# A Perceiver block on one core: reordered q/k weight columns, 8 KB row pieces, and a rounding moved by one step

### Which function is being tuned?

```python
def reference(x, ctx, ...):                       # x (4,256,256), ctx (4,4096,256), float32
    x = x + xattn(layernorm(x), ctx)              # softmax((h Wq.T+bq)(ctx Wk.T+bk).T / 16), then (h + attn v) Wo.T + bo
    x = x + attn(layernorm(x))                    # below
    x = x + ffn(layernorm(x))                     # phi logits, two softmaxes, 64 experts of 32 slots
    return x

def attn(h):
    q, k, v = split(h @ c_attn_w + c_attn_b, 3)   # 16 heads of 16 features: column = head*16 + feature
    scores = q k.T / 4, causal; a = softmax(scores)
    heads 0, 1, 2: a weighted by 1.6 on one third of the keys each, and normalised again
    return (a v) @ c_proj_w + c_proj_b
```

### Which lines change?

The columns of the q and k weights are rewritten on chip from head-major to feature-major order (column = feature*8 + head within a tile of 128), so that a stacked row's eight heads lie side by side in DRAM; the weights are loaded into a context buffer once that is free and eight ScalarE activations reorder and scale them in place of one that only scaled. The DRAM tensor has the half of the tokens as an outer dimension, so that eight heads of 512 tokens are one run of 8 KB where there were eight of 1 KB. The bias of q and k is loaded in 16 DMAs, in the new order. The loads of the self-attention's weights are spread: the output weights and biases go between the context's groups. At the end of the cross-attention the rounding of stage s and the taking of its rest move from the step of its projection to the next step, after that step's rounding of probabilities.

```diff
-    sp.dma_start(qk_dram[rows, :, :, tokens].rearrange("c p t -> p c t"), parts)...
+    sp.dma_start(qk_dram[rows, s // 4].rearrange("c p t -> p c t"), parts)...
         sp.dma_start(to[r * HD:(r + 1) * HD, heads_of(rows), :],
-                     qk_dram[rows, part, :, tokens].rearrange("(h i) t -> i h t", i=HD))...
+                     qk_dram[rows, s // 4, part].rearrange("(i h) t -> i h t", i=HD))...
...
+def load_input_weights(sp, to, by_head, w_in, c_attn_w):
+    weights = c_attn_w.rearrange("(j p) n -> p j n", p=P)
+    sp.dma_start(by_head, weights[:, :, 0:2 * D]).then_inc(w_in, 16)
+    sp.dma_start(to.w_qkv[:, :, 2 * D:], weights[:, :, 2 * D:]).then_inc(w_in, 16)
...
+def load_biases(sp, to, w_in, c_attn_b, c_proj_b):
+    for i in range(HD):
+        sp.dma_start(to.b_qk[i * HPH:(i + 1) * HPH, :], c_attn_b[0:2 * D].rearrange("(j h i) -> i h j", i=HD, h=HPH)[i],
...
+        w_by_head = ctx_in_sb[:, 0, :].rearrange("p (a n) -> p a n", a=DH)
...
-            with sp.Fori(1, B * NCH // SLOTS) as g:
+            with sp.Fori(1, NCH // SLOTS + 1) as g:
                 for s in range(SLOTS):
                     load(g, s)
-            load_attention_weights(sp, kept, w2_in, c_attn_w, c_attn_b, c_proj_w, c_proj_b)
+            load_output_weights(sp, kept, w2_in, c_proj_w)
+            with sp.Fori(NCH // SLOTS + 1, 2 * NCH // SLOTS + 1) as g: ...
+            load_biases(sp, kept, w2_in, c_attn_b, c_proj_b)
+            with sp.Fori(2 * NCH // SLOTS + 1, B * NCH // SLOTS) as g: ...
+            sp.wait_ge(split_g, NCH * LAST + SLOTS + 1)
+            load_input_weights(sp, kept, w_by_head, w2_in, c_attn_w)
...
                 if c == 0:                                   # ScalarE, last batch's steps
                     attended_turned(LAST - 1, pS[0])
                     act.wait_ge(w2_in, W2_IN)
-                    nc.scalar.activation(kept.w_qkv[:, :, 0:D], kept.w_qkv[:, :, 0:D], ACT.Identity, scale=ATT_SCALE)...
+                    for a in range(DH):
+                        for rows in range(2 * DH):
+                            cols = slice(rows * P, (rows + 1) * P)
+                            nc.scalar.activation(kept.w_qkv[:, a, cols].rearrange("p (i h) -> p i h", i=HD),
+                                                 w_by_head[:, a, cols].rearrange("p (h i) -> p i h", i=HD), ACT.Identity,
+                                                 scale=ATT_SCALE if rows < DH else 1.0).then_inc(wq_a, 1)
...
+                if c - 1 in QK_AT:
+                    high_part(QK_AT[c - 1])
                 if c < NCH - 2:
                     exps(LAST, c + 2)
-                if c in QK_AT:
-                    high_part(QK_AT[c])
-                if c in QK_AT:
-                    middle_part(QK_AT[c])
+                if c - 1 in QK_AT:
+                    middle_part(QK_AT[c - 1])
...
                 probs_low(LAST, c, True)                     # VectorE, last batch's steps
+                if c - 1 in QK_AT:
+                    rest_of(QK_AT[c - 1])
...
-                if c in QK_AT:
-                    rest_of(QK_AT[c])
...
-        qk_dram = nc.dram_tensor("qk_parts_dram", (2 * DH, NPART, P, B * S), BF16).ap()
+        qk_dram = nc.dram_tensor("qk_parts_dram", (2 * DH, 2, NPART, P, HALF), BF16).ap()
```

More of the change, by code:

```diff
@@ L115, in store_parts @@
 def store_parts(sp, kept, qk_dram, parts, s):
-    rows, tokens = qk_stage(s)
+    rows, _ = qk_stage(s)
     sp.wait_ge(kept.sem["low_g"], s + 1)
-    sp.dma_start(qk_dram[rows, :, :, tokens].rearrange("c p t -> p c t"), parts).then_inc(kept.sem[f"parts_out{s % 2}"], 16)
+    sp.dma_start(qk_dram[rows, s // 4].rearrange("c p t -> p c t"), parts).then_inc(kept.sem[f"parts_out{s % 2}"], 16)
 def stack_rows(sp, kept, qk_dram, q_rows, k_rows, s):
-    rows, tokens = qk_stage(s)
+    rows, _ = qk_stage(s)
     sp.wait_ge(kept.sem[f"parts_out{s % 2}"], 16 * (s // 2 + 1))
@@ L128, in stack_rows @@
         sp.dma_start(to[r * HD:(r + 1) * HD, heads_of(rows), :],
-                     qk_dram[rows, part, :, tokens].rearrange("(h i) t -> i h t", i=HD)).then_inc(kept.sem[f"rows_in{s}"], 16)
+                     qk_dram[rows, s // 4, part].rearrange("(i h) t -> i h t", i=HD)).then_inc(kept.sem[f"rows_in{s}"], 16)
 def focus_factor(dve, nc, kept, ident):
@@ L167, in key_focus, with load_output_weights @@
         nc.vector.tensor_scalar(keys, keys, kept.focus[extra, 0:1], None, ALU.add).then_inc(kept.sem["frows_v"], 1)
-def load_attention_weights(sp, to, w_in, c_attn_w, c_attn_b, c_proj_w, c_proj_b):
-    sp.dma_start(to.w_qkv[:], c_attn_w.rearrange("(j p) n -> p j n", p=P)).then_inc(w_in, 16)
+def load_output_weights(sp, to, w_in, c_proj_w):
     for j in range(DH):
@@ L178, in load_attention_weights @@
                              c_proj_w[first:first + HD, :]).then_inc(w_in, 16)
-    sp.dma_start(to.b_qk[:], c_attn_b[0:2 * D].rearrange("(j p) -> p j", p=P),
-                 allow_slow_non_contiguous=True).then_inc(w_in, 16)
+def load_biases(sp, to, w_in, c_attn_b, c_proj_b):
+    for i in range(HD):
+        sp.dma_start(to.b_qk[i * HPH:(i + 1) * HPH, :], c_attn_b[0:2 * D].rearrange("(j h i) -> i h j", i=HD, h=HPH)[i],
+                     allow_slow_non_contiguous=True).then_inc(w_in, 16)
     sp.dma_start(to.b_v[:], c_attn_b[2 * D:3 * D].rearrange("(a d) -> a d", a=1).broadcast_to([P, D])).then_inc(w_in, 16)
     sp.dma_start(to.b_proj[:], c_proj_b.rearrange("(a d) -> a d", a=1).broadcast_to([P, D])).then_inc(w_in, 16)
-    return 16 * (4 + 2 * DH * GH)
+def load_input_weights(sp, to, by_head, w_in, c_attn_w):
+    weights = c_attn_w.rearrange("(j p) n -> p j n", p=P)
+    sp.dma_start(by_head, weights[:, :, 0:2 * D]).then_inc(w_in, 16)
+    sp.dma_start(to.w_qkv[:, :, 2 * D:], weights[:, :, 2 * D:]).then_inc(w_in, 16)
 def cross_attention(nc, x_sb, x_stats, x_mv, ident, kept, x, ctx, Wq, bq, Wk, bk, Wv, bv, Wo, bo,
@@ L267, in cross_attention @@
         WQK_A, WOT_A, W2_A = range(1, 4)
+        WQ_A = 2 * DH * DH + 1
         LAST = B - 1
@@ L284, in tokens @@
             return slice(b * S, (b + 1) * S)
-        W2_IN = 16 * (4 + 2 * DH * 4)
+        W2_IN = 16 * (4 + HD + 2 * DH * GH)
         block = st.enter_context(nc.Block())
@@ L319, in _ @@
             load(0, 3)
-            with sp.Fori(1, B * NCH // SLOTS) as g:
+            with sp.Fori(1, NCH // SLOTS + 1) as g:
                 for s in range(SLOTS):
                     load(g, s)
-            load_attention_weights(sp, kept, w2_in, c_attn_w, c_attn_b, c_proj_w, c_proj_b)
+            load_output_weights(sp, kept, w2_in, c_proj_w)
+            with sp.Fori(NCH // SLOTS + 1, 2 * NCH // SLOTS + 1) as g:
+                for s in range(SLOTS):
+                    load(g, s)
+            load_biases(sp, kept, w2_in, c_attn_b, c_proj_b)
+            with sp.Fori(2 * NCH // SLOTS + 1, B * NCH // SLOTS) as g:
+                for s in range(SLOTS):
+                    load(g, s)
+            sp.wait_ge(split_g, NCH * LAST + SLOTS + 1)
+            load_input_weights(sp, kept, w_by_head, w2_in, c_attn_w)
             sp.dma_start(phi_cols[:], phi_b.rearrange("(p e) -> p e", p=P)).then_inc(phi_in, 16)
@@ L499, in project_qk @@
                 pe.wait_ge(h2T_a, 2)
-                pe.wait_ge(wq_a, 2)
+                pe.wait_ge(wq_a, WQ_A)
                 at_least(pe, rest_v, s - 1)
@@ L664, in high_part @@
                 rows, _ = qk_stage(s)
-                act.wait_ge(wq_a, 2)
+                act.wait_ge(wq_a, WQ_A)
                 act.wait_ge(qk2_mm, s + 1)
@@ L717, in _ @@
                     act.wait_ge(w2_in, W2_IN)
-                    nc.scalar.activation(kept.w_qkv[:, :, 0:D], kept.w_qkv[:, :, 0:D], ACT.Identity, scale=ATT_SCALE).then_inc(wq_a, 1)
+                    for a in range(DH):
[4 more added lines that the diff above has]
+                                                 scale=ATT_SCALE if rows < DH else 1.0).then_inc(wq_a, 1)
                     nc.scalar.activation(kept.b_qk[:, 0:DH], kept.b_qk[:, 0:DH], ACT.Identity, scale=ATT_SCALE).then_inc(wq_a, 1)
@@ L926, in _ @@
                     dve.wait_ge(split_g, NCH * B)
+                    dve.wait_ge(wq_a, WQ_A)
                     query_extras(nc, kept, q_rows)
```

### What did one profiled run look like?

The page is one execution under the profiler, slowest core; times in us unless marked ns, Lnnn a source line. Parts: engine busy times, 40 slices in busy tenths (PEclk is TensorE's granted clock), DMA queues, the critical chain, the costliest instruction groups (busy, mean ns, idle before and its releaser), DMA issues. The chain is left out here.

```text
span 686.2 us, 10442 instructions
## 1 busy us (share of the span) xinstructions
PE 612.3 (89%) x3740; PEld 478.5 (70%) x3740; DVE 396.4 (58%) x797; ACT 346.8 (51%) x1044; POOL 249.7 (36%) x206
## 2 busy tenths in 40 slices
PE   5998999999999989669896799989999886779998
PEld 5787999899989979548664576344447762448887
DVE  3765566676666654324776586868876368435000
ACT  2545444445345445432797484458888275751210
POOL 1352252232323341113478363233447139256000
PEclk8999999999999999989999799999999996699999
DMA  7122121111111300574078601200004436680000
GB/s 252 62 93 92 32 89 66 62 60 65 62 63 62 120 21 3 93 115 70 0 126 135 140 1 44 80 1 1 0 0 92 93 123 197 215 263 9 16 16 23
DMA packets 41992, 52.48 MB, mean 76 GB/s; under 512 B 4179, under 2 KB 37587, under 8 KB 41942
## 3 DMA queue, kind: packets, MB, share of 16 engines
q1 hardware_dynamic: 41942, 51.82, 28.6%
HBM read 47.60 MB, written 4.21 MB: 76 GB/s over the span
## 5 line engine op out<-in xcount | busy, mean ns | idle before, releaser
L358 POOL TENSOR_TENSOR ctx_lo<-front,ctx_hi 128x1024 fp32r<-128x1024 f32 x32 | 76.4, 2388 | 158.3 <-DVE ctx_hi L774 135.9
L464 PE MATMUL ps<-ctx_hi,pT_hi 128*128 128x256 f32 x256 | 77.4, 302 | 13.7 <-DVE pT_lo L789 13.7
L465 PE MATMUL ps<-ctx_lo,pT_hi 128*128 128x256 f32 x256 | 74.3, 290 | 0.0
L466 PE MATMUL ps<-ctx_hi,pT_lo 128*128 128x256 f32 x256 | 74.1, 290 | 0.0
L789 DVE TENSOR_TENSOR pT_lo<-ps,pT_hi 128x512 fp32r<-128x512 f32 x64 | 41.2, 686 | 52.7 <-ACT pT_hi L652 52.7
L629 ACT CAST ctxT_hi<-ps 128x512 fp32r<-128x512 f32 x64 | 34.6, 593 | 63.0 <-PE ps L421 62.8
L1684 PE MATMUL ps<-front,turned 128*128 128x512 f32 x128 | 64.2, 624 | 0.0
L1798 ACT ACTIVATE comb<-comb,cneg 128x64 f32<-128x64 f32 x160 | 62.8, 400 | 0.0
L464 PEld LDWEIGHTS ps<-ctx_hi,pT_hi 128*128 128x128 f32 x256 | 51.0, 199 | 15.2 <-DVE pT_lo L789 15.1
L1776 PE MATMUL ps<-front,comb 128*128 128x256 f32 x256 | 56.2, 379 | 0.0
L1631 POOL TENSOR_TENSOR disp<-disp,dinv 128x512 f32<-128x512 f32 x32 | 33.6, 1049 | 58.7 <-DVE dinv L1878 58.7
(11 more groups left out here) (227 smaller groups left out, 1403.5 us busy)
## 6 DMA issues: line engine op xcount, KB each, us to landing
front<-in_ctx_dram SPq DMA_DIRECT2D x32, 512.0 KB, 3.3
back<-in_L_ffn_expert_w_dram SPq DMA_DIRECT2D x11, 1024.0 KB, 5.7
turned<-in_L_ffn_expert_w_dram SPq DMA_DIRECT2D x5, 1024.0 KB, 5.4
disp<-qk_parts_dram SPq DMA_DIRECT2D x24, 128.0 KB, 4.5
disp<-in_L_ffn_phi_w_dram SPq DMA_DIRECT2D x1, 2048.0 KB, 11.5
front<-in_L_ffn_expert_b_dram SPq DMA_DIRECT2D x4, 512.0 KB, 10.6
qk_parts_dram<-scores SPq DMA_DIRECT2D x4, 384.0 KB, 2.6
front<-qk_parts_dram SPq DMA_DIRECT2D x12, 128.0 KB, 4.8
```

Source lines behind the costliest of these rows:

```text
L358: nc.gpsimd.tensor_tensor(ctx_lo[:, cols], ctx_in_sb[:, c % SLOTS, :], ctx_hi[:, cols].bitcast(F32), ALU.subtract).then_inc(split_g, 1)
L464: nc.tensor.matmul(pO[q][:, 0:D], pT_hi[:, c % 2, q, cols], hi, start=c == 0 and j == 0, stop=False)
L465: nc.tensor.matmul(pO[q][:, 0:D], pT_hi[:, c % 2, q, cols], lo, start=False, stop=False)
L466: last = nc.tensor.matmul(pO[q][:, 0:D], pT_lo[:, c % 2, q, cols], hi, start=False, stop=c == NCH - 1 and j == J - 1)
```

### How fast was the old version?

| what | before |
|---|---|
| median of 3 runs | 693.1 us (690.37 to 693.49) |
| the profiled execution's own time, and its span | 687.98 us, 686.2 us |
| TensorE matmul busy | 612.3 us (89%) |
| VectorE, ScalarE, GpSimd busy | 396.4 us, 346.8 us, 249.7 us |
| DMA packets, under 2 KB among them | 41992, 37587 |
| TensorE idle in 275 to 318 us (43 us) | 13.5 us |
| granted TensorE clock in 285 to 305 us | 0.83 of full speed |
| row loads: 36 of 128 KB each | 4.5 to 4.8 us from issue to landing (median) |

### What was predicted before the run?

The prediction took TensorE to bound the kernel at the cross-attention's end and in the self-attention. Its terms, 16 + 8 - 1.5 = 22.5 us less, gave 670.5 us, range 663 to 681.

### What happened to the run time?

The edit saved 2.5% of the run time.

The changed kernel takes 674.99 us (median of 4 runs, 673.64 to 676.32) beside 692.49 us for the kernel before (median of 4 runs, 690.37 to 693.49, where the table of before has three of them): a ratio of 0.9751, 95% interval 0.9719 to 0.9784, so 17.5 us less by the medians. The two profiled executions lie 13.7 us apart (672.5 and 686.2 us of span). The kernel before varied between 689.2 and 694.6 us over all its timed runs, and its profiled execution (687.98 us) was faster than any of them; so the traces account for 13.7 us, and the other 4 or so are spread among executions that have no trace here.

A forecast was written before the change was run, and what follows sets the result against it.

The forecast's parts named there:

- The waits of 3.2 us and the half clock behind them: Cross-attention's end: five TensorE waits total 13.0 us, restarts cost about 1.4 us each; later rounding returns about 16 us.
- The cost of reordering: ScalarE, step 0: eight strided activations instead of one add at most 4.5 us, 1.5 us of it charged to the path.
- 8 KB pieces should take 2 to 3 us off each of the last three cycles, so about 8 us of that wait goes: Self-attention: larger row-load pieces shorten the cycles in which stores queue, cutting about 8 us of TensorE's 10.3 us wait.
- the last stage's rows would still land in time: Cross-attention's end: with rounding one step later, the rows of stage 3 still land before they are needed; no size given.
- The sum: Both places together: 16 + 8 - 1.5 = 22.5 us less, which the experts' part should pass on.
- The feared case: 8 KB loads no faster, bias loads delay context loads, rows come after their need: about 698 us; slower given 0.04.

### Why was the prediction right in its direction and range, and what it mis-sized?

**The main cause** of the 17.5 us (692.49 to 674.99 us) is the rounding that moved one step later at the end of the cross-attention. With that move alone the kernel took 676.46 us, a ratio of 0.979 to the kernel before; with the reordered weights and the 8 KB pieces alone it took 690.16 us, a ratio of 0.998 whose interval (0.9956 to 1.001) holds no change.

**The waits of 3.2 us and the half clock behind them: right, and a little more than forecast.** At the end of the cross-attention TensorE multiplies the last batch's probabilities with the context in eight products. The prediction read that ScalarE, standing behind a projection, held back the next probabilities, that TensorE then waited 3.2 us in a step, and that each restart ran its first products at half clock; it expected about 16 us back. In the traces the third to the seventh product start 38.55 us apart before (270.50 to 309.05 us) and 21.82 us after (271.00 to 292.82 us), 16.73 us less; from the seventh to the eighth another 1.24 us came back, 17.97 us in all. With the move alone the third to the seventh start 21.81 us apart. One detail was misread: of the four restarts after 3.2 us only the last three ran at half clock (granted 0.50 of full speed, the lower of its two levels, 1.2 GHz, from 288.34, 298.72 and 309.05 us); the first ran at full clock (1.00 from 279.41 us). From 285 to 295 us the granted clock went from 0.83 to 1.00.

**The cost of reordering: of the right size, as far as it can be told.** The prediction charged 1.5 us for eight strided activations in place of one. They take 2.62 us where the one took 0.64 us. From the first to the third product it was 11.85 us before and with the move alone, and 13.37 us with the change, 1.52 us more. But 0.65 us of that lies in the first product, which began at half clock (0.50 from 257.63 us) before a reordering had begun; and with the reordering but the rounding put back the stretch took 12.51 us, 0.66 us more than before. So the price lies between about 0.7 and 1.5 us.

**"8 KB pieces should take 2 to 3 us off each of the last three cycles, so about 8 us of that wait goes": wrong, and the term that was mis-sized.** In the self-attention TensorE waited 10.3 us for the stacked rows of q and k to come back from DRAM. The prediction held that a stage's store was queued behind row loads made slow by their 1 KB pieces. From one stage's row loads to the next stage's it is 8.52 us on average with 8 KB pieces and 8.64 us with 1 KB pieces on the same schedule, 0.1 us a cycle in place of 2 to 3. TensorE's wait for rows went from 10.3 to 9.0 us with the change, and to 9.1 us with the moved rounding and no larger pieces at all; from the self-attention's first scores to a wait late in it (1.26 us for VectorE, before transposes of the experts' slot weights) it is 83.84 us before (317.32 to 401.16 us) and 83.76 us after (303.16 to 386.92 us). This term was worth 0.1 us, not 8; between kernels with the same place of the rounding, 1 KB against 8 KB, it is 0.45 us (rounding moved) and 1.0 us (rounding in its old place). The prediction took the piece's size for the limit without a row that showed it. The trace of before had one against it, since the load of the experts' slot weights, also in 1 KB pieces but to 128 partitions, lands 2 MB in 11.5 us, with the last rows still landing in its first microseconds; the DMA engines moved 338 GB/s in its best three microseconds, against some 130 for the rows:

```profile
disp<-in_L_ffn_phi_w_dram SPq DMA_DIRECT2D x1, 2048.0 KB, 11.5
```

**What limits the rows.** Written in loads of 48 partitions in place of 16, the same bytes take a cycle of 6.47 us, and the whole kernel 663.96 us; in eight loads of 48 partitions with 2 KB pieces it is 6.44 us and 665.76 us. From the first scores to the same late wait it is then 74.87 us in place of 83.76, 8.9 us less (7.3 us less with the eight loads): the 8 us that the prediction looked for were there, behind another lever. That it is the partitions of one load is what is left after the number of loads and the size of the pieces; both wide runs also stack the three parts in another order and read each of them twice, which no run tries by itself. The Trainium skill states a rule of this kind: its page "SBUF — State Buffer", section "Door 1: The DMA port swizzle", has the rate go by how many of the memory's 16 ports a load's partitions reach, four for partitions 0 to 15 and eight for 0 to 31 or 0 to 63. The trace agrees in direction (135 GB/s with loads of 16 partitions, 191 GB/s with loads of 48, stores included); the ports themselves no run here shows. The Trainium skill's page "DMA: Bandwidth & Descriptors", section "Specifications", puts the least piece for full rate at 512 B, with which 1 KB against 8 KB making no difference agrees.

**A step that the prediction left out: the rows now hold the block's end.** It said that the last stage's rows would still land in time, which held, but not that the other engines begin the self-attention only when SyncE has issued its last store of the cross-attention. That store went out at 302.09 us, held behind the row loads of the stages before it, and TensorE began the self-attention at 303.16 us after 3.75 us of waiting, where it had waited 0.48 us: 3.27 us of the 17.97 us were lost again, and its first matmuls then ran at half clock (granted 0.50 from 303.16 us, 1.00 from 317.32 us before). With loads of 48 partitions the store went out at 296.75 us and the wait was 0.48 us, which shows that it was the row loads that held it.

**The sum.** Shown by the traces from the first product of the last batch to the late wait in the self-attention: 17.97 us back, less 1.52 in the stretch with the reordering, less 3.31 from the eighth product to the self-attention's start, and 0.08 in the self-attention, 13.2 us, against a forecast of 22.5. (It is 142.51 us before and 129.29 us after.) The medians differ by 17.5 us, more than the traces show; the kernel before had been profiled in an execution faster than its timed ones, and what made the others longer stays open. So part of the forecast's nearness is luck: a term of 8 us did not come and 3.3 us were lost unforeseen, while 2 us came in at the waits beyond the forecast and some 4 us from where no trace looked.

**The feared case: half of it came, and did not hurt.** That 8 KB pieces move no faster than 1 KB ones held; but that the small bias loads would hold up the context, and that rows would come after their need because of the later rounding, did not. The first product of the last batch starts at 257.63 to 259.34 us in the four profiled kernels with these loads, and at 258.65 and 258.01 us in the two without, so nothing shows; and no wait for the rows of stage 3 appears.

### What carries over to other kernels?

In an engine that runs in order, put the work that others wait for ahead of work that itself must wait: moving a rounding one step later, with no work removed, gave about 2.1% here. Before loads are made of larger pieces, look for a load in the same trace that has the same pieces and a higher rate; if there is one, the pieces are not the limit, and what else differs between the two loads (here the number of partitions that one load writes) is the next thing to change. And when TensorE is made faster up to a block's end, look for who reaches that end last: here it was SyncE, whose last store stood behind loads.

### What did the runs show of the hardware that was not expected?

- The same 768 KB of a stage's rows, with the store of 384 KB between them, take a cycle of some 8.5 us (8.3 to 8.9) when written by loads of 16 partitions, whether in pieces of 1 KB or 8 KB, and 6.4 to 6.8 us (but for one of 7.95) when written by loads of 48 partitions, whether in two loads of 8 KB pieces or eight loads of 2 KB pieces.
- The DMA engines' busy share is no measure of that: from 285 to 295 us it was 0.82 at 135 GB/s (six loads of 16 partitions), 0.82 at 191 GB/s (two of 48) and 0.61 at 190 GB/s (eight of 48).
- Reordering a 128x128 block on ScalarE by a strided write and read cost little more than another activation of that size: 0.42 us each on average, where the exponentials of 128x128 scores in the same trace take 0.37 us. The eight took 2.62 us together, four times the 0.64 us of one plain 128x512 activation, for twice its elements.
